# Host-transposed x and adjacency in a four-layer graph kernel: TensorE transposes of them removed

### What is the reference?

```python
# x: (32, 512, 256), adj: (32, 512, 512) of 0 and 1, float32
# layer 0: attention of 8 heads over the neighbours
q, k, v = split_heads(x @ Wq + bq), split_heads(x @ Wk + bk), split_heads(x @ Wv + bv)
scores = einsum('bhqd,bhkd->bhqk', q, k) / sqrt(HD)
scores = where(adj[:, None, :, :] > 0, scores, NEG)
out = einsum('bhqk,bhkd->bhqd', softmax(scores), v) @ Wo + bo
x = layernorm(x + out)
# layer 1: h = (1 + eps) * x + adj @ x;  x = layernorm(x + relu(h @ W1 + b1) @ W2 + b2)
# layer 2: h = eps * x + adj @ x;  x = layernorm(x + silu(rmsnorm(h @ W1 + b1)) @ W2 + b2)
# layer 3: xn = layernorm(x) * gamma + beta;  d_out = adj.sum(axis=1);  d_in = adj.sum(axis=2)
#          L = eye - rsqrt(d_out)[:, None] * adj * rsqrt(d_in)[None, :]
#          x = layernorm(x + softplus(xn @ W_self + (L @ xn) @ W_neigh))
```

### What does the change do?

The host passes x and the adjacency a second time, with their last two axes swapped. The load of the swapped x goes to SBUF straight, and its high and low parts are made from there. For the second pair it is copied within device memory first and lands in the memory of its own low part. The swapped adjacency lands in a new staging buffer that both slots share, during attention; ScalarE rounds slot 0's in the last steps of the attention stream and slot 1's in layer 1. The degrees, the second mask of the first pair, the order of the loads and of the projections, and the number of warm-up transposes (13 to 40) change as well.

```diff
-WARM_UP = 13
+WARM_UP = 40
+DEGREE_AT, MASK_AT = 5, 8
+        ADJT_RAW = sb("adjT_raw", [P, NB, N])
+        XT_RAW = [[PT[:, 0, s, :, :].rearrange("p (a h) q -> p a (h q)", h=2) for s in SLOTS],
+                  [XT_LO[s][:, :, :].bitcast(F32) for s in SLOTS]]
...
-        work += work_xnT(0) + work_p1(0) + work_xT(0) + work_qk(0) + work_xnT(1) + work_adjT(0) + work_p1(1)
-        work += work_xT(1) + work_qk(1) + [(("v", 0, h), dve_v, (0, h)) for h in range(2)] + work_adjT(1)
+        work += work_xnT(0) + work_p1(0) + work_qk(0) + work_xnT(1) + work_p1(1)
+        work += work_qk(1) + [(("v at start", s, h), dve_v, (s, h), -s) for s in SLOTS for h in range(2)]
...
+                def load_adjT(it, s):
+                    if (it, s) != (1, 0):
+                        sp.wait_ge(*(act_adjT.at(it, (0, NB - 1)) if s else act_adjT.at(it, (1, NB - 1), 1)))
+                    sp.dma_start(ADJT_RAW[:, :, :], adjT_v[2 * it - 2 + s]).then_inc(*adjT_loaded.step(s))
...
+                        sp.wait_ge(*pe_hid.at(it, hids2[-1]))
+                        sp.wait_ge(xT_bounced, 16)
+                        for s in SLOTS:
+                            sp.dma_start(XT_RAW[1][s], xT_dram[s].rearrange("(c p) n -> p c n", p=P)
+                                         ).then_inc(*xT_loaded[s].step("x"))
...
-                transpose_x(0, 0)
                 first_qk(0, 0)
-                transpose_adj(0, 0)
-                transpose_x(0, 1)
                 first_qk(0, 1)
-                for half in range(2):
-                    project_v(0, 0, half)
-                transpose_adj(0, 1)
+                for s in SLOTS:
+                    for half in range(2):
+                        project_v(0, s, s, half)
...
                     both_weights(it, 0)
                     if it < PAIRS:
-                        transpose_x(it, 0)
+                        first_qk(it, 0)
                     adj_y(it, 0)
-                    if it < PAIRS:
-                        first_qk(it, 0)
                     transpose_xn(it, 1)
-                    if it < PAIRS:
-                        transpose_adj(it, 0)
                     both_weights(it, 1)
                     if it < PAIRS:
-                        transpose_x(it, 1)
+                        first_qk(it, 1)
                     adj_y(it, 1)
                     if it < PAIRS:
-                        first_qk(it, 1)
                         for half in range(2):
-                            project_v(it, 0, half)
-                        transpose_adj(it, 1)
+                            project_v(it, it, 0, half)
...
+                def keep_adjT(it, s, m):
+                    if m == 0:
+                        if it > 1:
+                            act.wait_ge(*pe_z.at(it, (s, 1), 1))
+                            act.wait_ge(*pool_deg.at(it, (s, 5), 1))
+                        act.wait_ge(*adjT_loaded.at(it, s))
+                    act.activation(ADJT[s][:, m, :], ADJT_RAW[:, m, :], ACT.Copy,
+                                   accum_out=DEG[s][:, 0, m:m + 1]).then_inc(*act_adjT.step((s, m)))
...
+                        if TILES <= i < TILES + NB:
+                            keep_adjT(it, 0, i - TILES)
                         if i == TILES + 3:
                             x_hi(it, 0, 0)
...
                     x_hi(it, 0, 1)
+                    for m in range(NB):
+                        keep_adjT(it, 1, m)
                     hidden(it, 1, 0, 2)
...
+                        elif i == DEGREE_AT:
+                            degree_in(0, 1)
+                        if i == MASK_AT:
+                            make_mask(it - 1, 1)
...
                     bias(it, 1, 0)
+                    degrees(it, 0)
                     bias(it, 1, 1)
+                    degrees(it, 1)
```

More of the change, by code:

```diff
@@ L134, with build @@
 N_ROWS = 4 * D + 2
-def build(nc, x, adj, Wq, Wk, Wv, Wo, W1, W2, V1, V2, W_self, W_neigh, columns, rows, out):
+def build(nc, x, adj, Wq, Wk, Wv, Wo, W1, W2, V1, V2, W_self, W_neigh, columns, rows, x_turned, adj_turned, out):
     ctx = ExitStack()
@@ L267, in once @@
             return ctx.enter_context(nc.semaphore(name))
-        qk_weights = once("qk_weights_loaded")
-        v_weights = once("v_weights_loaded")
+        wq_loaded, wk_loaded, wv_loaded = (once(f"{n}_loaded") for n in ("wq", "wk", "wv"))
+        columns_loaded, rows_loaded = once("columns_loaded"), once("rows_loaded")
         wo_loaded = once("wo_loaded")
@@ L291, in build @@
         v1_whole = w_up[2][1][:, :, :].bitcast(F32)
-        QK_LOADS, V_LOADS, WO_LOAD = 16 * 3, 16 * 2, 16
+        xT_bounced = once("second_pair_xT_in_scratch")
+        WO_LOAD = 16
         CONSTS = 4
@@ L316, in build @@
         x_loaded = [signal(f"x_loaded{s}", [], 16, ahead=["x"]) for s in SLOTS]
+        xT_loaded = [signal(f"xT_loaded{s}", [], 16, ahead=["x"]) for s in SLOTS]
+        adjT_loaded = signal("adjT_loaded", list(SLOTS), 16)
         adj_loaded = [signal(f"adj_loaded{s}", [], 16, ahead=["adj"]) for s in SLOTS]
@@ L353, in build @@
         act_xT = signal("act_xT", [], ahead=chunks)
-        act_adjT = signal("act_adjT", [], ahead=blocks)
+        act_adjT = signal("act_adjT", blocks)
         act_hi = signal("act_hi", qk1, ahead=qk0)
@@ L398, in build @@
         pool_out = signal("pool_out", blocks)
-        pool_deg = signal("pool_deg", [], ahead=[(s, n) for s in SLOTS for n in range(6)])
+        pool_deg = signal("pool_deg", [(s, n) for s in SLOTS for n in range(6)])
         def used(it, hid):
@@ L411, in build @@
             if i < 2:
-                work.append((("v", 1, i), dve_v, (1, i)))
+                work.append((("v in stream", 1, i), dve_v, (1, i)))
             if 0 <= t < TILES:
@@ L438, in work_p1 @@
             return [(("p1", s, b), dve_yl, (s, b)) for b in range(NB)]
[L440 to L444, removed]
         def work_wo(s, h):
@@ L467, in in_entry, with v_key @@
         def in_entry(key):
-            return key[0] in ("xT", "adjT") or key[:2] == ("v", 0) or key[0] == "qk" and key[2] == 0
+            return key[:2] == ("v at start", 0) or key[0] == "qk" and key[2] == 0
+        def v_key(turn, s, half):
+            return ("v in stream" if s and turn > 1 else "v at start", s, half)
         def ran(it, key):
+            if key[:2] == ("v at start", 1):
+                return it == 0
+            if key[0] == "v in stream":
+                return it > 1
             if key[0] in ("v1T", "v1_gram"):
@@ L483, in bank_read @@
                 elif work[n][0] is not None and ran(it - back, work[n][0]):
-                    return work[n][1].at(it, work[n][2], back)
+                    return work[n][1].at(it, work[n][2], back + sum(work[n][3:]))
                 else:
@@ L490, in build @@
         adj_v = adj.rearrange("g (t p) m -> g p t m", p=P)
+        xT_v = x_turned.rearrange("g (c p) n -> g p c n", p=P)
+        adjT_v = adj_turned.rearrange("g (t p) n -> g p t n", p=P)
         out_v = out.rearrange("g (t p) d -> g p t d", p=P)
@@ L638, in half_qk @@
                         last.then_inc(*pe_qk.step((s, g, w)))
[L640 to L659, removed]
                 def first_qk(it, s):
@@ L669, in first_qk, with project_v @@
                             half_qk(it, s, 0, w, c)
-                def project_v(it, s, half):
-                    bank = work_bank(("v", s, half))
-                    pe.wait_ge(*bank_read(it, ("v", s, half)))
+                def project_v(it, turn, s, half):
+                    bank = work_bank(v_key(turn, s, half))
+                    pe.wait_ge(*bank_read(it, v_key(turn, s, half)))
                     if (it, s, half) == (0, 0, 0):
@@ L887, in _ @@
                                       STK[s][:, 1, j, :], start=True, stop=True).then_inc(*pe_scores.step(i))
-                        if i < 2:
-                            project_v(it, 1, i)
+                        if i < 2 and it > 1:
+                            project_v(it, it, 1, i)
                         t = i - LAG
@@ L1113, in _ @@
                 act.preload_act_table_set(EXP_AND_LN)
-                act.wait_ge(qk_weights, QK_LOADS)
+                act.wait_ge(wq_loaded, 16)
                 split_qkv(0)
                 xT_hi(0, 0)
+                act.wait_ge(wk_loaded, 16)
                 split_qkv(1)
+                xT_hi(0, 1)
+                act.wait_ge(columns_loaded, 16)
                 for w in range(2):
                     hi_part(0, 0, 0, w)
-                act.wait_ge(v_weights, V_LOADS)
+                act.wait_ge(wv_loaded, 16)
                 split_qkv(2)
-                keep_adjT(0, 0, range(2))
-                xT_hi(0, 1)
-                keep_adjT(0, 0, range(2, NB))
                 for w in range(2):
                     hi_part(0, 1, 0, w)
-                keep_adjT(0, 1)
                 def split_hi(name, hi, source, made):
@@ L1237, in _ @@
                         soft_log(it, 1, part)
```

(33 more changed lines are left out.)

79 lines of the change are left out of this document (34 added, 45 removed).

### Where does the old version spend its time?

How to read it: one execution, slowest core, us unless ns; L and a number is a source line. 1 busy time by engine, 2 the same in 40 slices (tenths; PEclk the granted TensorE clock), 3 DMA queues, 4 the chain that set the end, 5 groups by cost and what they waited for, 6 DMA issues and landing times.

```text
span 547.8 us, 8505 instructions; the slowest of 8 cores (520.5 to 547.8 us)
## 1 busy us (share of the span) xinstructions
PE 500.1 (91%) x3031; PEld 398.0 (73%) x3031; DVE 373.8 (68%) x852; ACT 304.6 (56%) x621; POOL 116.9 (21%) x105
## 2 busy tenths in 40 slices
PE   4849999999989999999989899999998999999990
PEld 4648666665879887889869666667587887789870
DVE  1538767777466753668865977776739775549876
ACT  2428888975154313746384778887634332644652
POOL 1331001002044450101324730000128351001101
PEclk8868888888888889999998888888888889999996
DMA  7689295933400010003166628280130000000002
GB/s 227 196 245 266 79 260 184 236 97 99 172 0 2 1 59 0 1 2 97 38 159 165 177 77 200 78 223 2 35 101 1 0 1 0 1 1 1 1 0 77
DMA packets 28120, 48.78 MB, mean 89 GB/s; under 512 B 2032, under 2 KB 12272, under 8 KB 28016
## 3 DMA queue, kind: packets, MB, share of 16 engines
q1 hardware_dynamic: 28080, 48.26, 32.1%
HBM read 36.72 MB, written 14.68 MB: 94 GB/s over the span
## 4 chain that ended last, share of the span: by engine, by line
PE 77%; DVE 11%; DMA 4%; issue 3%; ACT 3%; POOL 1%; SPq 1%; POOLq 0%; DVEq 0%; ACTq 0%
PE bank L756 13%; PE bank L897 11%; PE bank L733 8%; PE bank L929 8%; PE bank L886 7%; PE bank L712 6%; PE bank L635 4%; PE bank L814 3%; PE bank L697 3%; PE bank L715 3%; DMA pT<-in_adj 2%; DVE xn L1333 2%; PE bank L682 2%; PE bank L778 2%; PE bank L850 2%
## 5 line engine op out<-in xcount | busy, mean ns | idle before, releaser
L1507 DVE CUSTOM_DVE_ANT_0 masked<-bank,mask 128x512 f32<-128x512 f32 x128 | 85.6, 686 | 41.5 <-PE bank L886 38.4
L1157 ACT ACTIVATE probs<-masked,nmax 128x512 f32<-128x512 f32 x128 | 91.6, 716 | 14.4 <-DVE nmax L1507 14.0
L897 PE MATMUL bank<-ident,probs 128*128 128x128 f32 x512 | 89.2, 305 | 2.8 <-ACT probs L1157 2.0
L897 PEld LDWEIGHTS bank<-ident,probs 128*128 128x128 f32 x512 | 69.8, 153 | 19.4 <-issue 7.5
L1674 POOL TENSOR_SCALAR ve<-mv 128x4 f32<-128x4 f32 x20 | 4.8, 242 | 294.9 <-DVE mv L1320 294.9
L886 PE MATMUL bank<-stk 128*128 128x512 f32 x128 | 67.2, 527 | 0.3 <-DVE nmax L1507 0.2
L1394 DVE TENSOR_TENSOR hid_lo<-hid_z_cat,hid_hi 128x512 fp32r<-128x512 f32 x48 | 39.9, 837 | 33.4 <-ACT hid_z_cat L1066 28.0
L1149 ACT ACTIVATE pT<-bank 128x512 f32<-128x512 f32 x80 | 46.8, 585 | 15.1 <-PE bank L897 15.0
L929 PE MATMUL bank<-pT,vn 128*32 128x256 f32 x512 | 46.2, 444 | 2.4 <-DVE ag L1541 2.4
L886 PEld LDWEIGHTS bank<-stk 128*128 128x128 f32 x128 | 27.5, 216 | 26.1 <-DVE nmax L1507 22.2
L712 PE MATMUL bank<-adjT,stk 128*128 128x512 f32 x128 | 37.4, 440 | 5.2 <-issue 5.2
(11 more groups left out here) (170 smaller groups left out, 1155.6 us busy)
## 6 DMA issues: line engine op xcount, KB each, us to landing
stk<-qk_parts SPq DMA_DIRECT2D x64, 256.0 KB, 6.8
qk_parts<-pT SPq DMA_DIRECT2D x8, 512.0 KB, 4.1
qk_parts<-xn SPq DMA_DIRECT2D x8, 512.0 KB, 3.6
v_lo<-whole_V SPq DMA_DIRECT2D x4, 1024.0 KB, 9.0
res<-in_x SPq DMA_DIRECT2D x4, 512.0 KB, 3.7
probs<-in_adj SPq DMA_DIRECT2D x2, 1024.0 KB, 10.9
pT<-in_adj SPq DMA_DIRECT2D x2, 1024.0 KB, 10.1
w_lo<-whole_W SPq DMA_DIRECT2D x3, 512.0 KB, 6.4
```

The costliest lines, as they stand in the source:

```text
L897: last = pe.transpose(bank[:, k * P:(k + 1) * P], PR[:, t % PROBS, k * P:(k + 1) * P], ident[:, :])
L1157: act.activation(PR[:, i % PROBS, :], SM[:, i % MASKED, :], ACT.Exp, scale=-1.0, bias=NMAX[:, i % MASKED:i % MASKED + 1], accum_out=RS[:, ...
L1507: dve.tensor_tensor_reduce(SM[:, i % MASKED, :], banks[4 + i % SCORE_BANKS][:, :], MASK[s][:, b, :], -float(HD) ** -0.5, 3.0e38, ALU.add, ...
```

### How long did it take before?

| | before |
|---|---|
| median of 3 runs | 550.74 us |
| the profiled execution, its own time | 549.94 us |
| its span, slowest core (cores: 520.5 to 547.8) | 547.8 us |
| TensorE (PE) busy | 500.1 us, 91% |
| VectorE (DVE) busy | 373.8 us, 68% |
| ScalarE (ACT) busy | 304.6 us, 56% |
| GpSimd (POOL) busy | 116.9 us, 21% |
| first score product of pair 1 | at 39.6 us |
| granted TensorE clock, 32 to 126 us and 140 to 262 us | 0.79 and 0.90 |

### What happened to the run time?

The kernel now needs 3.4% less time.

| | before | after |
|---|---|---|
| median | 550.62 us (4 runs, 550.05 to 552.34) | 532.48 us (4 runs, 531.25 to 558.69) |
| ratio | | 0.966, 95% interval 0.964 to 0.968 |
| the profiled execution, its own time | 549.94 us | 532.95 us |
| its span, slowest core (all cores) | 547.8 us (520.5 to 547.8) | 531.1 us (522.3 to 531.1) |
| TensorE busy | 500.1 us | 463.9 us |

What follows compares the result with a forecast made beforehand. The prediction took TensorE as the limit in the seam and as held up at the entry by slot 1's adjacency. Terms: 9 + 5 - 2 - 2 = 10 us gained, giving 540.5 us, range 533 to 547.

Steps and rivals of the forecast that it cites:

- Entry: Entry stage: TensorE's 11.0 us of waiting for and transposing slot 1's adjacency go, first score at about 30 us; gain 9 us.
- its strongest other side: Entry and attention ends: added loads delay stacked q and k, copies wait for staging; about 556 us; slower overall given 0.07.
- Seam: Between the pairs, TensorE the limit: transposes of adjacency and x, 7.0 us, go; part filled VectorE waits, so gain 5 us.
- End of attention: End of each attention: ScalarE's four copies, 2.4 us, push back last-tile copies TensorE waits for; loss 1 us per pair, 2 total.
- Mask and degree in the stream: First attention stream: slot 1's mask and in-degree, 1.23 and 2.29 us on VectorE, move in; 2 of 3.5 us counted lost.

### Why was the prediction wrong?

The forecast was 540.5 us, in a range of 533 to 547, from a gain of 9 us in the entry and 5 in the seam and a loss of 2 us in the attention stream and 2 at its end, 10 us in all (550.74 - 10 is 540.7). Measured were 532.48 us, 18.1 us less than the 550.62 us of before. That the kernel came out faster, as forecast, was luck: the terms of the sum did not bring it.

**The main cause of the measured outcome is TensorE's granted clock, not the work saved.** In the comparison behind the result the kernel before took 550 to 552 us. In its profiled execution six of eight cores ran at 0.81 of the clock for 161 us at a time, four of them twice; the changed kernel had a mean of 0.957 to 0.969 on all cores. For the other executions of before no clock is on record, but their times tell the same: 30 executions of it without a reduced core, on three chips, took 527.7 to 533.8 us. When the two ran beside each other again and only executions without a reduced core (mean granted clock under 0.945) are compared, they take 532.68 us (median of 8) and 532.99 us (median of 12). Inside the one profiled execution of before, core 0 had the full clock and finished in 520.5 us, core 7 was at 0.81 through both attentions and for 77 and 56 us behind them, and finished in 547.8 us; 24.4 of the 27.3 us between them came after the first score. The change does take part in it: on one chip 15 of 23 executions of before were reduced and 0 of 12 of the changed kernel. On another chip 1 of 19 of before was, so how much the change wins depends on the chip.

**The step that failed: every term was priced on the page of the slowest core, and its clock was taken to stay.** The prediction took 550.74 us less the sum of what leaves and enters, and never set core 7 at 547.8 us beside core 0 at 520.5 us, which the cores' view of before showed. No work differs between them, so the time after was uncertain by 27 us before any term was counted.

**The sum itself failed as well.** Without a reduced core, the kernel with TensorE's transposes put back in both places took 536.49 us (median of 9), beside 532.99 us for the changed kernel and 532.68 us for the one before. So taking the transposes away was worth 3.5 us, where 14 were counted, and the rest of the change cost 3.8 us, where 4 were counted; each has an interval of 1.5 to 1.7 us to either side.

**Entry, counted as 9 us: the size was near, the value was not.** The first score did start 7.8 us earlier on the slowest core (39.6 to 31.8 us; 6.8 between medians without a reduced core). But attention 1, from first to last score, became 9.3 us longer (81.6 to 90.9 us). TensorE stood still for 7.47 us at tile 32, the first that needs slot 0's second group of heads, waiting for a store of q and k that stood behind loads filling the DMA engines to 0.96 and landed 19.0 us after its issue, where it took 5.0 us in the kernel before with 40 warm-ups. Behind the standstill TensorE was at half clock for 10.2 us (0.50 from 76 to 85 us). With the standstill for the adjacency and the transposes put back in the entry alone the kernel took 530.6 us, the same as before beside it (530.4); the changed kernel was not run there. The way in which this could happen, added loads that hold up q and k, stood in the prediction as its strongest other side, but for the first store, and priced at a loss of the whole 9 us; it hit the third store and took about that. With 2 MB of traffic added to the old kernel alone, the time rose by 5.6 us. With three of the loads put behind the critical store the wait moved to tile 48 (6.66 us), and the kernel took 527.3 us; one that kept the order took 529.2 us on the same chip, with 13 warm-ups, and the kernel before 532.86 without a reduced core. Four executions of each do not tell the first two apart.

**Seam, counted as 5 of 7 us: right in kind, a term too large.** The seam shrank from 37.1 to 34.5 us, 2.6 us, between medians without a reduced core. With the transposes put back in the seam it was 3.4 us longer, for 7.0 us of TensorE time. Waits do not account for the rest, as TensorE's idle time there rose only from 2.5 to 3.1 us on the slowest core. The clock accounts for much of it: behind waits of 1.82 us for VectorE and 0.53 us for ScalarE TensorE ran at half clock for 6.8 us, and the 48 products with w_cat, the weights of layer 3, part of them in that stretch, took 469 and 461 ns on the mean (high and low part) instead of 398 and 395. On the one core without half clock there the seam took 32.9 us, 4.2 us less than before and near the 5 that were counted.

**End of attention, counted as a loss of 2 us: mis-sized.** The stage from the last score of the first pair to its layer 3 did not grow (127.7 to 127.3 us), nor did the stage behind the second attention (155.7 to 155.3 us). ScalarE's four copies fell into time in which it would have waited for VectorE, and 0.70 us of waiting was left.

**Mask and degree in the stream, counted as a loss of 2 us:** they stand in the first 16 tiles, which took 19.4 us instead of 18.7, while the value projection of slot 1 had left them. With all transposes back, and so no wait at tile 32, attention 1 was 3.6 us longer than before (85.2 against 81.6 us). So the rest of the change costs more than 2 us in the stream, but no run separated mask and degree from the added traffic.

**What stays open** is why the changed kernel draws the reduced clock less. It did draw it once, in the 558.69 us of the result. It is not the number of warm-ups (13 in the changed kernel: 0 of 4 reduced; 40 in the old one: 5 of 6). A wait at tile 32 alone does not keep the reduced clock away (added to the old kernel: 7 of 10). With TensorE's transposes back in entry and seam it was 3 of 12, between 0 of 12 and 15 of 23, and two of the three were of the form that the changed kernel has too, so the transposes are at most a part of it. What else the change moved, VectorE's and ScalarE's work and the projections, was not tried by itself.

### What carries over to other kernels?

Look at the spans and the clock of all cores before pricing anything: if cores with equal work differ by 27 us, the page of the slowest is a page of its clock, and a ratio of medians can be one of clocks. Compare executions with the same granted clock, and count separately how often each kernel gets the lower one. A wait taken away at the entry is worth little if a queue of transfers sets the end of the next stage: add up the megabytes up to each store that the compute waits for, and look at how long each store takes to land. Putting other loads behind one store can hold up the next, as the wait that moved to tile 48 showed. And look at the granted clock behind each new wait: in the seam the half clock behind two short waits cost about 1.9 us (34.8 against 32.9 us).

### What did the runs show of the hardware?

The reduced clock comes in pairs of cores and in long stretches that do not keep to the stages. In the profile of the kernel before it began at 42 to 44 us, early in attention 1, on cores 2 to 7, and ended at 204 to 205 us. On core 7 that is 77 us into the layers behind, in which TensorE was busy for 74.38 of 78 us. On cores 4 to 7 it came again from 283 or 284 us to 445 or 446. Each stretch lasted 161 to 162 us. In other executions of the kernel before, cores 0 and 1 ended at 547.6 and 546.7 us with a mean of 0.872 and 0.879, while 2 to 7 ended at 522.8 to 530.0 us with 0.974 and over; in another, cores 2, 3, 6 and 7 had 0.921 to 0.930 and ended at 535.3 to 540.0 us. A mean of about 0.92 goes with one such stretch, as in cores 2 and 3 of the first profile (attention 1 in 89.4 and 87.6 us, attention 2 in 84.0 and 83.2), and one of 0.87 with two. The price was 8 us in an attention that takes 80 to 83 at the full clock, and 5 us in the layers behind the first (132.9 against 127.7). Executions with a mean under 0.85 on some cores exist for both kernels (558.69 us after, 559.87 us before); no profile shows one. How often it comes depends on the chip: 1 of 19, 9 of 13 and 15 of 23 executions of the same kernel on three of them.

TensorE's busy time rose with the clock's fall, in one program from 462.3 us (before, core 0) to 500.1 us (before, core 7). A fall of busy time from 500.1 to 463.9 us after a change that removes transposes looks like their removal, and is almost all clock.
